# Attention biases as a weight row, batch 0 first, and layer norms applied by ScalarE

### What is the reference?

```python
def layernorm(x):
    return (x - mean(x)) / sqrt(var(x) + 1e-5)

def moe(x):                       # D = 128, F = 512, E = 8, TOP_K = 2
    logits = (x @ gate_w + gate_b) / 0.9
    probs = softmax(top2_of(logits))
    h = gelu(x @ w1[e] + b1[e])                    # every expert e
    out = sum_e(probs[e] * (h @ w2[e] + b2[e]))
    return layernorm(out) * ln_g + ln_b

def attention(x):                 # 16 heads of 64
    qm, km = elu(x @ wq + bq) + 1, elu(x @ wk + bk) + 1
    v = x @ wv + bv
    kv = einsum('nshd,nshm->nhmd', km, v)
    z = 1 / (einsum('nlhd,nhd->nlh', qm, km.sum(1)) + 1e-6)
    return einsum('nlhm,hmf->nlf', einsum('nlhd,nhmd,nlh->nlhm', qm, kv, z), wo) + bo

x = x + 0.5 * moe(layernorm(x))
x = x + attention(layernorm(x))
x = x + 0.5 * moe(layernorm(x))
```

### Which lines change?

- Layer-normed tokens sum to zero over their features. So row 0 of wq and wk is subtracted from all rows, feature 0 of the transposed tokens is set to 16, and row 0 of the weights becomes (bias + 1) / 16. The separate bias product of `K` goes; `Q` takes the form of `K`: one Exp on ScalarE, and a VectorE operation that reads PSUM.
- The order of the steps and of the first loads changes: batch 0 is routed and its dense units begin before the other batches are normalised.
- `norm` of the attention and of the second mixture, and a new step `fnorm` for the expert sums, are done by ScalarE; VectorE computes minus mean times inverse deviation for it (`centre`). The layer norms of the first tokens stay on VectorE.

```diff
 ORDER = """
-stats.0.0.0.2 stats.0.0.2.4 stats.0.1.0.4 marks norm.0.0.0.2 norm.0.0.2.4 tr.0.0.0.2.C norm.0.1.0.4 tr.0.0.2.4.C
-tr.0.1.0.4.C lg.0.0.C lg.0.1.C glog.0.0 rank.0.0 stats.0.2.0.4 stats.0.3.0.4 probs.0.0 bias.A norm.0.2.0.4
...
+stats.0.0.0.2 stats.0.0.2.4 norm.0.0.0.2 norm.0.0.2.4 tr.0.0.0.2.C tr.0.0.2.4.C lg.0.0.C glog.0.0 rank.0.0 probs.0.0
+bias.A up.0.0 up.0.1 stats.0.1.0.4 stats.0.2.0.4 norm.0.1.0.4 down.0.0 stats.0.3.0.4 up.0.2 down.0.1 gain up.0.3
+tr.0.1.0.4.C down.0.2 up.0.4 norm.0.2.0.4 norm.0.3.0.4 down.0.3 up.0.5 marks tr.0.2.0.4.C lg.0.1.C lg.0.2.C glog.0.1
...
-                done, n = (feature_ready if kind == "K" else X_ready), feature_use[st] + 1
+                done, n = feature_ready, feature_use[st] + 1
...
-            sp.dma_start(gw[:, :], gate_w).then_inc(small_loaded, 16)
-            sp.dma_start(gb[:, :], gate_b.partition_broadcast(P)).then_inc(small_loaded, 16)
             load_expert(1)
             sp.dma_start(b2all[:, :, :].rearrange("p e d -> p (e d)"),
                          b2.rearrange("e d -> (e d)").partition_broadcast(P)).then_inc(b2_loaded, 16)
+            sp.dma_start(gw[:, :], gate_w).then_inc(small_loaded, 16)
+            sp.dma_start(gb[:, :], gate_b.partition_broadcast(P)).then_inc(small_loaded, 16)
             sp.dma_start(x[:, ST:2 * ST, :], x_v[:, ST:2 * ST, :]).then_inc(x_loaded[1], 16)
             load_expert(2)
+            sp.dma_start(x[:, 2 * ST:3 * ST, :], x_v[:, 2 * ST:3 * ST, :]).then_inc(x_loaded[2], 16)
             load_expert(3)
-            sp.dma_start(x[:, 2 * ST:3 * ST, :], x_v[:, 2 * ST:3 * ST, :]).then_inc(x_loaded[2], 16)
+            sp.dma_start(x[:, 3 * ST:, :], x_v[:, 3 * ST:, :]).then_inc(x_loaded[3], 16)
             load_expert(4)
-            load_expert(5)
-            sp.dma_start(x[:, 3 * ST:, :], x_v[:, 3 * ST:, :]).then_inc(x_loaded[3], 16)
-            load_expert(6)
-            load_expert(7)
...
+            fill(0, 24)
+            load_expert(5)
+            sp.dma_start(gain[:, :], ln_g.partition_broadcast(P)).then_inc(ln_loaded, 16)
+            sp.dma_start(shift[:, :], ln_b.partition_broadcast(P)).then_inc(ln_loaded, 16)
+            fill(24, 48)
+            load_expert(6)
+            fill(48, 72)
+            load_expert(7)
+            fill(72, 96)
+            fill(96, per)
+            for u, b in enumerate((bq, bk)):
                 sp.dma_start(stage[:, u, :], att_w[u]).then_inc(aw_loaded[u], 16)
+                sp.dma_start(row0[u], att_w[u][0, :].partition_broadcast(P)).then_inc(aw_loaded[u], 16)
+                sp.dma_start(km[0:1, u, :], b.rearrange("h m -> (h m)").rearrange("(a n) -> a n", a=1)).then_inc(aw_loaded[u], 16)
...
-                        pe.wait_ge(bkr_ready, 1)
                     ts_ = slice(i * P, (i + 1) * P)
                     for j in range(2):
                         cs = slice(j * BANK, (j + 1) * BANK)
-                        split3(ps(st)[:, cs], xh[:, n % 2, ts_], xl[:, n % 2, ts_], Ah[:, 1, cs], Al[:, 1, cs], True, False)
-                        last = nc.tensor.matmul(ps(st)[:, cs], ones2[:, :], bkr[:, cs], start=False, stop=True)
+                        last = split3(ps(st)[:, cs], xh[:, n % 2, ts_], xl[:, n % 2, ts_], Ah[:, 1, cs], Al[:, 1, cs], True, True)
...
+                elif kind == "norm" and a[0] != FFN1:
+
+                    j, n, t0, t1 = a
+                    s = stats_no[("stats", *a)]
+                    if j == ATT:
+                        if n == 0:
+                            act.wait_ge(fold_read, 4)
+                    elif n >= 2 and t0 == 0:
+                        wait_full(act, last_tr(j, n - 2))
+                        c = routed_no[j, n - 2]
+                        act.wait_ge(scattered[c % 2], 16 * 2 * ST * (c // 2 + 1))
+                    act.wait_ge(centre_ready, centre_no[st] + 1)
+                    for t in range(t0, t1):
+                        dst = xn[:, ST * n + t, :] if j == ATT else tok_of(j, n)[:, t, :]
+                        last = nc.scalar.activation(dst, x[:, ST * n + t, :], ACT.Identity, bias=centre[:, s, t:t + 1], scale=rstd[:, s, t:t + 1])
+                    last.then_inc(row_ready, 1)
+                elif kind == "fnorm":
+
+                    r, n, t0, t1 = a
+                    s = ostats_of(st)
+                    src = combined(r, n)
+                    act.wait_ge(centre_ready, centre_no[st] + 1)
+                    for t in range(t0, t1):
+                        last = nc.scalar.activation(src[:, t, :], src[:, t, :], ACT.Identity, bias=centre[:, s, t:t + 1], scale=rstd[:, s, t:t + 1])
+                    last.then_inc(sum_centred, 1)
...
-                    if r == FFN2 and k == 0:
-                        act.wait_ge(feature_ready, len(feature_use))
...
-                    nc.scalar.copy(xh[:, n % 2, :], ps(st)[:, 0:TOK]).then_inc(axh_ready, 1)
-                elif kind == "K":
-                    n, i = a
+                    if n == 0:
+                        act.wait_ge(aw_ready, 2)
+                    nc.scalar.activation(xh[:, n % 2, :], ps(st)[:, 0:TOK], ACT.Identity, bias=row_add[:, :], scale=row_keep[:, :])\
+                        .then_inc(axh_ready, 1)
+                elif kind in ("K", "Q"):
...
-                elif kind == "Q":
-                    n, j = a
-                    k = feature_use[st]
-                    wait_full(act, st)
-                    act.wait_ge(feature_ready, k - 1)
-                    if n == 0:
-                        act.wait_ge(b_full, PER_FFN)
-                    for q in range(2):
-                        cs = slice(q * BANK, (q + 1) * BANK)
-                        bias = cols[:, 32 + 2 * j + q:33 + 2 * j + q]
-                        nc.scalar.activation(X[:, fslot(k), cs], ps(st)[:, cs], ACT.Exp, bias=bias)
-                        last = nc.scalar.activation(R[:, fslot(k), cs], ps(st)[:, cs], ACT.Relu, bias=bias)
-                    last.then_inc(X_ready, 1)
...
+                    dve.wait_ge(rstd_ready, s + 1)
+                    if j == FFN1:
+                        for t in range(t0, t1):
+                            last = nc.vector.tensor_scalar(tok_of(j, n)[:, t, :], x[:, ST * n + t, :], mv[:, s, t, 0:1], rstd[:, s, t:t + 1],
+                                                           ALU.subtract, ALU.mult)
+                        last.then_inc(tok_ready, 1)
                     else:
-                        if j == FFN2 and n >= 2 and t0 == 0:
-                            wait_full(dve, last_tr(j, n - 2))
-                            c = routed_no[j, n - 2]
-                            dve.wait_ge(scattered[c % 2], 16 * 2 * ST * (c // 2 + 1))
-                    dve.wait_ge(rstd_ready, s + 1)
-                    for t in range(t0, t1):
-                        dst = xn[:, ST * n + t, :] if j == ATT else tok_of(j, n)[:, t, :]
-                        last = nc.vector.tensor_scalar(dst, x[:, ST * n + t, :], mv[:, s, t, 0:1], rstd[:, s, t:t + 1], ALU.subtract, ALU.mult)
-                    last.then_inc(tok_ready, 1)
+                        nc.vector.scalar_tensor_tensor(centre[:, s, t0:t1], mv[:, s, t0:t1, 0], -1.0, rstd[:, s, t0:t1], ALU.mult, ALU.mult)\
+                            .then_inc(centre_ready, 1)
...
-                elif kind == "fin":
+                elif kind == "fnorm":
 
                     r, n, t0, t1 = a
                     s = ostats_of(st)
-                    src = combined(r, n)
-                    dve.wait_ge(stats_ready, s + 1)
+                    dve.wait_ge(rstd_ready, s + 1)
+                    nc.vector.scalar_tensor_tensor(centre[:, s, t0:t1], mv[:, s, t0:t1, 0], -1.0, rstd[:, s, t0:t1], ALU.mult, ALU.mult)\
+                        .then_inc(centre_ready, 1)
+                elif kind == "fin":
+
+                    r, n, t0, t1 = a
+                    src = combined(r, n)[:, t0:t1, :]
+                    xt = x[:, ST * n + t0:ST * n + t1, :]
                     if place[st] == 0:
                         dve.wait_ge(ln_ready, 1)
-                    for t in range(t0, t1):
-                        last = nc.vector.scalar_tensor_tensor(src[:, t, :], src[:, t, :], mv[:, s, t, 0:1], gain[:, :], ALU.subtract, ALU.mult)
-                    link(last)
-                    dve.wait_ge(rstd_ready, s + 1)
+                    dve.wait_ge(sum_centred, place[("fnorm", *a)] + 1)
+                    link(nc.vector.tensor_tensor(src, src, gain[:, :].unsqueeze(1).to_broadcast([P, t1 - t0, P]), ALU.mult))
                     dve.wait_ge(x_shifted, place[("xsh", r, n)] + 1)
-                    for t in range(t0, t1):
-                        xt = x[:, ST * n + t, :]
-                        last = nc.vector.scalar_tensor_tensor(xt, src[:, t, :], rstd[:, s, t:t + 1], xt, ALU.mult, ALU.add)
-                    last.then_inc(x_added, 1)
-                elif kind == "bkrow":
-
-                    dve.wait_ge(bk_loaded, 32)
-                    dve.wait_ge(consts_ready, 1)
```

(93 more changed lines are left out.)

68 lines of the change are left out of this document (26 added, 42 removed).

### What did one profiled run look like?

One profiled execution on the slowest core, in us unless ns is written; L12 is line 12 of the kernel. 1 busy time (PEld: TensorE's weight loads), 2 busy tenths in 40 slices (PEclk: granted clock), 3 DMA queues, 4 the chain that ended last, 5 costly groups with the idle time before them and its releaser, 6 DMA issues.

```text
span 510.3 us, 8053 instructions
## 1 busy us (share of the span) xinstructions
PE 462.1 (91%) x2673; PEld 368.5 (72%) x2673; DVE 247.1 (48%) x706; ACT 211.2 (41%) x488; POOL 209.2 (41%) x314
## 2 busy tenths in 40 slices
PE   4999996999999998699999997988899899998991
PEld 4789995999999654346555644654599798998890
DVE  4755253221021358786678867677614000136662
ACT  1234442545554464217433521710454444454440
POOL 3773771056010476765252326487302000177510
PEclk9589997999999998899899899977999999999996
DMA  8994111127766100110000000001223677112200
GB/s 260 368 426 165 52 48 58 31 74 216 205 166 193 41 22 1 51 32 0 2 0 2 0 1 15 26 33 41 63 64 97 207 209 231 48 55 60 63 22 10
DMA packets 54367, 46.71 MB, mean 92 GB/s; under 512 B 4739, under 2 KB 47796, under 8 KB 53686
## 3 DMA queue, kind: packets, MB, share of 16 engines
q1 hardware_dynamic: 50500, 39.35, 24.8%
q0 software_dynamic: 3072, 6.30, 4.0%
q10 hardware_dynamic: 754, 0.55, 0.3%
HBM read 29.14 MB, written 17.04 MB: 90 GB/s over the span
## 4 chain that ended last, share of the span: by engine, by line
PE 59%; POOL 11%; DVE 10%; issue 8%; SPq 5%; DMA 3%; ACT 2%; DVEq 0%; POOLq 0%; ACTq 0%
PE psA L627 15%; PE psB L646 14%; PE psC L758 5%; PE psB L707 5%; POOL sorted L1304 5%; POOL got L1319 4%; PE psA L553 4%; PE psA L688 3%; PE psA L555 3%; PE psA L554 3%; DVE qm L1214 2%; PE psA L749 2%; POOL rstd L1254 1%; PE psC L581 1%; PE psC L603 1%
## 5 line engine op out<-in xcount | busy, mean ns | idle before, releaser
L827 ACT ACTIVATE R<-psA,cols 128x256 f32<-128x256 f32 x192 | 75.2, 476 | 80.8 <-PE psA L627 80.8
L646 PEld LDWEIGHTS psB<-W,R 128*128 128x128 f32 x768 | 93.8, 193 | 6.9 <-ACT R L827 3.2
L646 PE MATMUL psB<-W,R 128*128 128x128 f32 x768 | 94.5, 276 | 3.1 <-ACT R L827 2.4
L1319 POOL DMA_INDIRECT got<-sorted,slots x48 | 46.5, 969 | 90.6 <-DMA sorted<-ysb 75.8
L627 PE MATMUL psA<-xTd,W 128*128 128x256 f32 x256 | 66.7, 408 | 0.0
L1253 POOL TENSOR_SCALAR ve<-mv 128x4 f32<-128x4 f32 (+1 forms) x23 | 8.6, 373 | 127.0 <-DVE mv L925 126.5
L627 PEld LDWEIGHTS psA<-xTd,W 128*128 128x128 f32 x256 | 50.2, 206 | 6.7
L827 ACT ACTIVATE R<-psA,b1o 128x256 f32<-128x256 f32 x88 | 34.5, 475 | 31.6 <-PE psA L627 31.6
L1099 DVE TENSOR_TENSOR ysb<-psB,b2r 128x256 f32<-128x256 f32 x22 | 9.3, 425 | 72.8 <-PE psB L646 72.8
L646 PEld LDWEIGHTS psB<-wr,R 128*128 128x128 f32 x352 | 42.7, 192 | 1.1
L646 PE MATMUL psB<-wr,R 128*128 128x128 f32 x352 | 42.8, 275 | 0.0
(11 more groups left out here) (232 smaller groups left out, 763.8 us busy)
## 6 DMA issues: line engine op xcount, KB each, us to landing
wr<-in_L_ffn_w_dram SPq DMA_DIRECT2D x44, 256.0 KB, 3.2
sorted<-qm SPq DMA_DIRECT2D x5, 1536.0 KB, 15.4
xsb<-sorted SPq DMA_DIRECT2D x38, 128.0 KB, 3.0
sorted<-ysb SPq DMA_DIRECT2D x38, 128.0 KB, 2.0
W<-in_L_ffn_w_dram SPq DMA_DIRECT2D x14, 256.0 KB, 6.1
b2r<-in_L_ffn_b_dram SPq DMA_DIRECT2D x22, 64.0 KB, 3.5
x<-in_L_attn_x_dram SPq DMA_DIRECT2D x3, 256.0 KB, 6.5
got<-sorted,slots POOLq DMA_INDIRECT x48, 2.5
```

The costliest lines, as they stand in the source:

```text
L646: last = nc.tensor.matmul(bank(g)[:, t * P:(t + 1) * P], hid[:, g % 2, c * ROWS + t * P:c * ROWS + (t + 1) * P], w[:, c, :], start=(c == 0 ...
L827: last = nc.scalar.activation(hid[:, g % 2, cs], ps(st)[:, cs], ACT.Gelu, bias=bias)
L1319: nc.gpsimd.indirect_dma_start(out=got[:, c % 2, k, t, :], out_offset=None, in_=xs[:, :], in_offset=bass.IndirectOffsetOnAxis(ap=slots[:, ...
```

### How fast was the old version?

| | before |
|---|---|
| time, median of 3 runs | 514.95 us (514.43 to 515.1) |
| the profiled execution's own time | 512.07 us |
| its span in the trace | 510.3 us |
| TensorE matmul busy | 462.1 us (91%) |
| TensorE weight load busy | 368.5 us (72%) |
| VectorE busy | 247.1 us (48%) |
| ScalarE busy | 211.2 us (41%) |
| GpSimd busy | 209.2 us (41%) |
| mean granted TensorE clock | 0.942 |

### Did it help?

Faster: a run takes 4.3% less time than it did.

| | before | after |
|---|---|---|
| time, median | 514.69 us (513.6 to 515.1) | 492.24 us (489.82 to 494.98) |
| profiled execution, its span | 512.07 us, 510.3 us | 489.82 us, 488.1 us |
| TensorE matmul busy | 462.1 us | 435.0 us |
| VectorE, ScalarE, GpSimd busy | 247.1, 211.2, 209.2 us | 230.5, 216.0, 210.6 us |

The ratio is 0.957, with a 95% interval of 0.951 to 0.963: 22 us less, where 16 were forecast.

The account below looks back on a forecast made before the run. In the attention, where the change acts most, TensorE was taken to set the pace. The terms summed as 514.95 - 13 - 2 - 2 + 1 = about 499 us, 8 times in 10 between 492 and 507.

Parts of the forecast that it names:

- The bias product of the keys: Attention: two extra products per key tile, 13.8 of 510.3 us of the chain, vanish when folded into the weights: -13 us.
- The reason given: Attention, TensorE: each extra product contracts only two rows, yet takes 490 ns like any other 512 columns.
- the query tile and the layer norms: Attention: four ScalarE passes (2.8 us) become one exponential (1.12 us), normalisation moves to ScalarE; few waits shorten: -2 us.
- strongest way to a slower time: Routing behind dense units, scatters about 10 us later, layer-norm round trips 8 us in attention: 518 us; any slower result 0.05.
- The start: First expert product needs batch 0 alone; worth only what scatters, ending at 78 us, move up with earlier token loads: -2 us.
- The end: Last layer norm gets a ScalarE pass over two tiles, about half of a 0.70 us pass, and two hops: +1 us.
- reading PSUM: Attention, query tile: VectorE gains little on its pass of 1.37 us, as it now reads PSUM.

### Why was the prediction right, and short by 7 us?

The forecast was 499 us, between 492 and 507, and the kernel took 492.2: faster, as said, at the edge of the range. The main cause of the 22 us is that the bias products of the keys left TensorE: taken out of the kernel before with nothing else changed, they gave 13.0 us. The rest, about 9 us, came in the attention from the new query tile and bias rows, and only together with the new order of steps.

**The bias product of the keys.** The prediction took 13 us from it, and the size was right for the kernel before: with the product alone left out it took 501.3 us against 514.2, 13.0 us less, and with the old operations in the new order of steps leaving it out gave 13.5 us (515.3 to 501.8). In the finished kernel, a product of zeros put back cost 16 us by the medians (492.2 to 508.5) and 10.6 at least.

The reason given was partly wrong. The prediction said that a product of two rows takes what any other of 512 columns takes, and its 13.8 us for 32 of them are 0.43 us for each. The starts on TensorE show more. A key tile's second half before (start us, duration us, the fifth row belongs to the next step):

```profile
229.88 0.50 PE L553 MATMUL psA<-Ah,xh 128*128 128x512 f32 x1
230.22 0.40 PE L554 MATMUL psA<-Al,xh 128*128 128x512 f32 x1
230.46 0.39 PE L555 MATMUL psA<-Ah,xl 128*128 128x512 f32 x1
230.77 0.50 PE L688 MATMUL psA<-bkr,ones 2*128 2x512 f32 x1
231.20 0.51 PE L553 MATMUL psA<-xh,Ah 128*128 128x512 f32 x1
```

and after:

```profile
210.17 0.40 PE L574 MATMUL psA<-Ah,xh 128*128 128x512 f32 x1
210.41 0.39 PE L575 MATMUL psA<-Al,xh 128*128 128x512 f32 x1
210.64 0.40 PE L576 MATMUL psA<-Ah,xl 128*128 128x512 f32 x1
210.87 0.39 PE L574 MATMUL psA<-Ah,xh 128*128 128x512 f32 x1
```

From start to start a full product takes 0.23 us, the one of two rows 0.43 us (0.41 to 0.43 for all 32 of them), and the products next to it lose 0.1 us each. Four products took 1.32 us, three take 0.70: an estimate of 0.62 us for each of 32, or 19.8 us of TensorE's time at the full clock. The weight loads of the same stretch show where the extra time stands:

```profile
230.22 0.19 PEld L555 LDWEIGHTS psA<-Ah,xl 128*128 128x128 f32 x1
230.77 0.18 PEld L688 LDWEIGHTS psA<-bkr,ones 2*128 2x128 f32 x1 [0.36 <-issue]
231.20 0.19 PEld L553 LDWEIGHTS psA<-xh,Ah 128*128 128x128 f32 x1 [0.25 <-issue]
```

The load for a full product that follows a full one (230.22) starts with the product before it, 0.24 us ahead of its own (230.46). The load for the product of two rows, and the one for the product behind it, start no sooner than their own products, so they are not hidden. No run tried a bias product of 128 rows, so that the number of rows is what keeps the loads back isn't shown.

Not all of this became time. With the product left out of the kernel before, TensorE's busy time in the attention fell by 17.2 us and its idle time grew by 6.9, as it met the other engines' waits sooner: 10.3 us in the profiled executions, 13.0 by the medians of the whole kernel. The mean duration of a row (490 ns against 400) hides the 0.62 us, since durations of following matmuls overlap. The Trainium skill, page "TensorE: Matmul & The Clock Gate", Part 2 ("What happens when you issue a matmul"), has a matmul's throughput go by its columns alone; the trace agrees in that two rows are no cheaper, and differs in that they were dearer.

**The attention beside the product.** The prediction gave 2 us for the query tile and the layer norms. This is the term that was too small: against a kernel with the old operations, without the bias product and in the new order (501.8 us), the change's bias rows and query tile gave 7 to 9 us. With them, and all layer norms on VectorE, it took 494.5. The 7 is the difference of the medians, the 9 sets each against the kernel before that was timed beside it (512.2 and 514.2), and the ranges, 499.3 to 505.1 and 490.7 to 495.1, put it at 4 or more. ScalarE's four passes of 0.70 us became one of 1.11 us, and VectorE's feature pass waits less for it. The waits of the attention (what waited, for what: total us, times, longest us) with the old operations in the new order, the product included:

```profile
DVE qm L1204 <- ACT R L878: 11.4, 8, 2.6
...
PE psC L751 <- DVE qm L1204: 8.1, 2, 4.3
```

and with bias rows and new query tile, layer norms on VectorE:

```profile
DVE qm L1188 <- ACT X L874: 4.5, 7, 1.8
PE psC L759 <- DVE qm L1188: 2.7, 2, 1.8
```

VectorE's wait for ScalarE fell by 6.9 us, and TensorE's wait for VectorE's pass, ahead of the denominators, by 5.4 (without the product, the old operations show the same waits, 11.4 and 8.2). Against that stand 2.9 us in which TensorE now waits for the same pass to free a PSUM buffer. The pass itself became cheaper too, from 22.9 us for 16 to 19.4; the last section shows why.

The layer norms on ScalarE gave nothing that can be told from the spread: 492.2 us with them, 494.5 without, in ranges that overlap.

**The order of the steps.** The prediction treated it as an earlier start and added the parts up. They don't add. By itself the order gave nothing (old operations in the new order: 515.3 us, with the kernel before at 512.2 beside it), and the new operations in the old order took 529.1 us. Together they took 492.2. The new query tile holds its PSUM buffer until VectorE's pass has read it, where before the buffer was free after ScalarE's. In the old order TensorE waited 10.2 us for that buffer in the attention, with the layer norms still on VectorE (512.0 us), and 2.9 us in the new order (494.5 us). With the layer norms on ScalarE too, a normalisation in ScalarE's queue kept TensorE idle 4.8 us at the start of the second mixture. So about 9 of the 22 us, what is left beside the product's 13, are there only because operations and order changed together. The prediction's strongest way to a slower time, 518 us, was made of scatters 10 us later and 8 us of longer round trips of the layer norms. In the finished kernel neither shows, as the scatters ended earlier and the layer norms on ScalarE made no difference that can be told; in the old order of steps the layer norms on ScalarE did cost 17 us (512.0 to 529.1).

**The start.** Forecast 2 us, measured 2.7 at the end of the first mixture (169.3 to 166.6 us): the first dense product moved from 18.8 to 11.9 us, the first routed block from 84.5 to 81.9 us. The chain leads to it through the scatters, as said; the last of them has landed at 79.0 us against 80.4 (the prediction's 78 us is where its issue ends), and the load behind it took 2.0 us against 3.3. The 2.7 is no close figure, since the border moves between kernels that open alike: in four others with the new order the first mixture ended at 165.5 to 168.5 us (leaving out the one in which VectorE stood at the bias rows), in three others with the old at 167.7 to 169.3.

**The end.** Forecast +1 us for the longer last layer norm. From the end of the last matmul to the end of the span it is 11.2 us before and 11.9 us after, +0.7. The timeline of its last operations after shows the added step (start us, duration us, line, what, idle before):

```profile
479.97 0.16 DVE L1163 SCALAR_TENSOR_TENSOR centre<-mv,rstd 128x2 f32<-128x2 f32 x1 [0.59 <-POOL rstd L1271]
480.17 0.88 ACT L841 ACTIVATE accd<-accd,centre,rstd 128x128 f32<-128x128 f32 x2 [6.10 <-DVE centre L1163]
481.08 0.42 DVE L1173 TENSOR_TENSOR accd<-accd,gain 128x256 f32<-128x256 f32 x1 [0.95 <-ACT accd L841]
```

The second mixture as a whole still took 1.1 us less (147.6 to 146.6 us), which is within the 146.2 to 148.8 us that it took in the other kernels with the new order.

What stays open: how the 7 to 9 us divide between ScalarE's shorter work and VectorE's cheaper pass per query tile, and which moves in the order matter. The granted clock is part of it, and no run held it fixed. In the attention of the kernel before without the bias product TensorE was busy 158.6 us at a clock of 0.92 and idle 24.5; after, with as many products, it was busy 150.1 us at 0.96 and idle 24.9. So what the change gained there beside the product stands in those two traces as products at a higher clock, and not as less idle time. Whether the shorter waits raised the clock isn't shown. Between executions it differs as well: after, the two at a mean of 0.959 took 489.8 and 490.5 us, the two at 0.947 took 494.0 and 495.0. The 13.0 us of the product need no higher clock, as it was 0.93 with it and 0.92 without.

### What carries over to other kernels?

Cost a small matmul by the distance of starts in the timeline, its neighbours included, and not by its duration or its rows. Where engines walk one fixed order, an operation and its place are one change: if a buffer is now released by another engine, look which step next needs it and move the reader ahead of that step. Judge a move of work between engines by what will stand behind it in the new engine's queue, not by that engine's idle share.

### What did the runs show of the hardware?

A VectorE operation with two inputs in SBUF can be held up by a GpSimd operation that is already running. In the kernel before the query's feature pass, usually 1.22 us, took 2.92 us behind GpSimd's addition (timeline):

```profile
184.05 4.95 POOL L1383 TENSOR_TENSOR kt<-kt,km 128x1024 f32<-128x1024 f32 x2
187.16 2.92 DVE L1193 SCALAR_TENSOR_TENSOR qm<-X,R 128x1024 f32<-128x1024 f32 x1 [1.69 <-ACT R L867]
```

Two more of the 16 passes, which met a GpSimd operation of 1,024 columns, took 1.87 and 2.39 us; beside GpSimd's operations of 4 columns and its DMA issues they kept to 1.23. Where the pass had started first, it kept to 1.23 us and the GpSimd operation took 2.31 where 1.90 is usual. After, the pass reads one of its inputs from PSUM, and none of 16 was longer than 1.222 us (count, ns min/median/max), though two ran wholly or almost wholly beside such an operation (the timeline of one of them below):

```profile
L1210 DVE SCALAR_TENSOR_TENSOR qm<-X,psA x16: 1186/1221/1222, 180.7 to 312.7; 128x1024 f32<-128x1024 f32 x16
...
181.29 4.91 POOL L1408 TENSOR_TENSOR kt<-kt,km 128x1024 f32<-128x1024 f32 x2
182.03 1.22 DVE L1210 SCALAR_TENSOR_TENSOR qm<-X,psA 128x1024 f32<-128x1024 f32 x1 [0.16 <-ACT X L899]
```

Its busy time fell from 22.9 to 19.4 us, where the prediction expected little from reading PSUM; the three longer passes before account for 3.5 us. The new small `centre` operation has two SBUF inputs and pays instead, 1.24 us where 0.16 is usual:

```profile
215.08 1.26 POOL L1314 TENSOR_TENSOR x<-x,shift 128x512 f32<-128x512 f32 x1
215.13 1.24 DVE L1163 SCALAR_TENSOR_TENSOR centre<-mv,rstd 128x4 f32<-128x4 f32 x1 [0.32 <-POOL rstd L1271]
```

The Trainium skill, page "GPSIMD Engine Reference", section 1, says that GpSimd shares its SBUF interfaces with VectorE and contends with operations of two SBUF inputs; both traces agree.
